# Loading x in four parts, and two changes in the order of TensorE's waits, in a fused attention and feed-forward kernel

### Which function is being tuned?

```
x:   4 sequences of 2048 tokens, 512 wide                (float32)
xn = layernorm(x)
q, k, v = xn @ w_qkv.T, in 16 heads of 32
phi(z) = exp(z @ rf.T / 8 - |z|)                         (64 random features)
kv[f, d] = sum over tokens of phi(k)[f] * v[d]
s  = (phi(q) @ kv) / (phi(q) . sum of phi(k) + 1e-6) @ w_out.T + b_out
h  = layernorm(gelu(xn @ ternary(W_fc).T)) * ln_w + ln_b
g  = silu(h @ ternary(W_proj).T)
out = x + s * g
```

### Which lines change?

Three things are changed. A tile of x is loaded by four transfers of 256 KB in place of one of 1024 KB, and each waits only until its own 128-token row of the buffer has been split; the wait on `x_in` counts four transfers. In the key and value tile that follows a feed-forward stage, the first two groups of values no longer wait for `p_free`; they still wait for `a_yb`, which counts the feed-forward results read from the same banks. In the first query tile of each sequence, the matrix products of the first query features are issued ahead of the square sums of the queries and of one group of the next query projection.

```diff
             def load_x(m):
 
                 src = snap(sp, m % (B * TB))
-                sp.wait_ge(ln_lo, 4 * m)
-                sp.dma_start(xln, x_v[ds(src, 1)].rearrange("a p s d -> p (a s) d")).then_inc(x_in, 16)
+                for s in range(SUB):
+                    sp.wait_ge(ln_lo, 4 * m + s - 3)
+                    sp.dma_start(xln[:, s, :], x_v[ds(src, 1), :, s, :].rearrange("a p d -> p (a d)")).then_inc(x_in, 16)
...
-            def project_v(u, off, s, low=None):
-
-                pe.wait_ge(p_free, u + 4 + s + 1)
+            def project_v(u, off, s, low=None, waits=True):
+
+                if waits:
+                    pe.wait_ge(p_free, u + 4 + s + 1)
                 o = proj[s % 2][:, :]
...
+                q_features(f, qk0, 0)
                 square_sums(32 * b + 16, 8 * b + 4)
                 fill(0)
-                q_features(f, qk0, 0)
                 fill(1)
                 norms_T(4 * b, b)
...
                 for s in range(2):
                     if after_ffn:
                         pe.wait_ge(a_yb, 4 * n + s + 1)
-                    project_v(u, off, s)
+                    project_v(u, off, s, waits=not after_ffn)
...
             def x_stats(m):
-                dve.wait_ge(x_in, 16 * m + 16)
+                dve.wait_ge(x_in, 64 * m + 16)
```

### What does the profiler show before the change?

One profiled execution on the slowest core, in us unless ns is written; L12 is line 12 of the kernel. 1 busy time (PEld: TensorE's weight loads), 2 busy tenths in 40 slices (PEclk: granted clock), 3 DMA queues, 4 the chain that ended last, 5 costly groups with the idle time before them and its releaser, 6 DMA issues. The chain is left out here.

```text
span 2020.6 us, 40062 instructions
## 1 busy us (share of the span) xinstructions
PE 1958.6 (97%) x13765; PEld 917.5 (45%) x13765; DVE 1527.6 (76%) x2777; ACT 1056.7 (52%) x1779; POOL 435.8 (22%) x422
## 2 busy tenths in 40 slices
PE   6979999999999999999999999999999999999997
PEld 3544334444455433444455534444445653344443
DVE  6877775688977676588887687568888768657889
ACT  5675434555555443455555553455555544345554
POOL 3342000022344100012244310002225330000221
PEclk9999999999999999999999999999999999999998
DMA  5220000011111000001111000001101100000112
GB/s 185 85 105 1 1 1 11 11 52 42 42 55 41 1 1 11 0 21 62 37 38 58 27 1 1 12 0 63 35 33 59 48 7 1 1 11 11 34 39 73
DMA packets 33404, 66.58 MB, mean 33 GB/s; under 512 B 3190, under 2 KB 3324, under 8 KB 32764
## 3 DMA queue, kind: packets, MB, share of 16 engines
q1 hardware_dynamic: 33276, 64.89, 9.6%
HBM read 48.10 MB, written 16.78 MB: 32 GB/s over the span
## 5 line engine op out<-in xcount | busy, mean ns | idle before, releaser
L855 ACT ACTIVATE arena<-bank 128x512 f32<-128x512 f32 (+1 forms) x600 | 345.7, 594 | 314.0 <-PE bank L407 289.0
L407 PE MATMUL bank<-wpj,arena 128*128 (+1 forms) x2048 | 485.0, 379 | 3.0 <-ACT xat L855 1.5
L407 PE MATMUL bank<-xT,wfc 128*128 (+1 forms) x2048 | 482.0, 379 | 0.0
L407 PE MATMUL bank<-xT,wqkv 128*128 128x512 f16 (+1 forms) x1536 | 353.4, 383 | 5.0 <-DVE arena L1505 2.5
L855 ACT ACTIVATE arena<-arena,wn 128x512 f16<-128x512 f32 x256 | 184.8, 722 | 291.2 <-PE bank L407 288.3
L407 PEld LDWEIGHTS bank<-wpj,arena 128*128 128x128 f16 x2048 | 195.5, 98 | 254.1 <-ACT xat L855 18.4
L407 PEld LDWEIGHTS bank<-xT,wfc 128*128 (+1 forms) x2048 | 198.9, 98 | 241.9 <-issue 4.0
L1694 DVE SCALAR_TENSOR_TENSOR arena<-arena,wn 128x512 f16<-128x512 f32 x255 | 207.5, 814 | 133.8 <-ACT arena L855 128.6
L407 PEld LDWEIGHTS bank<-xT,wqkv 128*128 128x128 f16 x1536 | 144.8, 98 | 198.2 <-issue 28.0
L1703 DVE TENSOR_TENSOR arena<-arena 128x512 f32<-128x512 f32 x239 | 212.4, 889 | 0.0
L1240 POOL TENSOR_TENSOR xat<-xat,S (+1 forms) x60 | 88.4, 1473 | 438.8 <-DVE xat L1748 438.8
(11 more groups left out here) (189 smaller groups left out, 2199.5 us busy)
## 6 DMA issues: line engine op xcount, KB each, us to landing
S<-in_L_attn_x SPq DMA_DIRECT2D x17, 1024.0 KB, 5.4
out<-xat SPq DMA_DIRECT2D x64, 256.0 KB, 2.0
kvb<-in_L_attn_x SPq DMA_DIRECT2D x62, 256.0 KB, 2.6
S<-in_L_attn_w_qkv SPq DMA_DIRECT2D x3, 1024.0 KB, 7.4
S<-in_L_ffn_W_fc SPq DMA_DIRECT2D x3, 1024.0 KB, 4.8
S<-in_L_ffn_W_proj SPq DMA_DIRECT2D x3, 1024.0 KB, 5.3
xat<-in_L_attn_w_out SPq DMA_DIRECT2D x1, 1024.0 KB, 11.8
xat<-in_L_ffn_W_fc SPq DMA_DIRECT2D x1, 1024.0 KB, 4.7
```

What stands on the lines that cost most here:

```text
L407: return nc.tensor.matmul(o, lhsT, rhs, start=start, stop=stop, skip_group_check=True, **kw)
L855: return nc.scalar.activation(o, i, f, **kw)
```

### What were the times without the change?

| | us |
|---|---|
| median of 3 runs | 2022.27 (2021.3 to 2027.63) |
| the profiled execution, its own time | 2022.4 |
| its span in the profile | 2020.6 |
| TensorE (PE) busy | 1958.6 (97%) |
| VectorE (DVE) busy | 1527.6 (76%) |
| ScalarE (ACT) busy | 1056.7 (52%) |
| GpSimd (POOL) busy | 435.8 (22%) |

### What did the forecast say?

TensorE was taken to bound the kernel, so only idle time could come back: 2.4 (values) + 1.0 (load) + 0.3 (setup) + 1.6 (query features) = 5.3 us, from 2022.3 to 2017.0 us, range 2013.5 to 2020.5.

### Faster or slower?

The kernel needs nearly the same time, 0.22% less.

| | before | after |
|---|---|---|
| median, 20 runs each (us) | 2024.65 (2021.3 to 2028.24) | 2020.18 (2017.82 to 2022.71) |
| ratio, 95% interval | | 0.9978 (0.9972 to 0.9984) |
| span of the profiled execution (us) | 2020.6 | 2017.8 |
| TensorE busy (us) | 1958.6 | 1955.1 |

The kernel is 4.5 us faster; by the interval, 3.2 to 5.7 us. The single runs of a kernel lie 5 to 7 us apart, so one pair of profiles, here 2.8 us apart, says little of the total, but shows each wait.

What follows compares the result with a forecast made beforehand.

Steps and rivals of the forecast that it cites:

- What bounds the kernel: TensorE, busy 1958.6 of 2020.6 us, runs in order; only idle time that no later wait takes up comes back.
- Values without the ring's wait: After three feed-forward stages the second value group's 0.79 us wait for VectorE's last key split goes: 2.4 us back.
- The load in four parts: In the tile behind each feed-forward stage, x landing sooner cuts VectorE's wait: 0.35 us, three times, 1.0 us saved.
- The load in the setup stage: In the setup stage the parts of x queue behind a weight load, so only 0.3 us is saved.
- Query features first: First query features moved into the wait for the last square: 0.3 us in three sequences, 0.8 in the first, together 1.6.
- The strongest way to slower: Four issues delay x's last quarter and output rows; TensorE waits 1 us more in twelve tiles: about 2029 us, chance 0.04.

Runs made afterwards that it cites:

- the first four experiments: Values alone, load in parts alone, query features alone, and values with query features, each against the kernel before: 2023.3, 2023.85, 2021.28 and 2021.02 us.

### Why was the prediction right in its sum and wrong in its parts?

The prediction gave 2017.0 us from 2022.3, 5.3 us less, with 0.26%; measured were 4.5 us less, 0.22%, from 2024.65 to 2020.18 us. The main cause is the order of the first query features, which alone took the kernel from 2024.06 to 2021.28 us (ratio 0.9987, interval 0.9978 to 0.9997), in part by time saved ahead of later work and in part by a higher granted clock of TensorE. That the sum came near is luck: the values and the load were counted at 3.4 us and gave 1.0, and the clock, worth some 2 us, had no term. The absolute time of 2020.18 us lies 3.2 us above the 2017.0 forecast, just inside the range that ended at 2020.5, as the kernel before took 2024.65 us over twenty runs and not the 2022.27 of the first three.

**What bounds the kernel, "the change can give back only pieces of its idle time": right in the bound, too narrow in the rest.** TensorE is busy 97% of the span before and after, and a saving counted where its later work started sooner. But its named waits add up to 46.3 us before and 46.7 after while its busy time fell from 1958.6 to 1955.1 us: part of the gain is in blocks that are no longer interrupted, part in the clock.

**Values without the ring's wait, 2.4 us, "what follows on TensorE does not hang on it": right up to the next tile.** TensorE ran ahead by 0.94, 0.93 and 0.99 us, rather more than the 0.79 us of each wait, since the two blocks of 2.75 us ran as one of 5.34. The prediction also saw that the wait on x would then grow by as much.

**The load in four parts, "x landing about 1 us sooner or more absorbs nearly all of it": this is the step that failed.** From the start of GpSimd's last split of a row to VectorE's first use of x it took 7.8, 6.9 and 6.7 us before, 6.6, 7.4 and 7.1 us with the values alone, and 6.7, 7.3 and 6.9 us with the full change: on average 7.1, 7.0 and 7.0. In the full change the parts gained nothing here, and the queue of SyncE had reached them only when the last row was nearly free. An output store and a row load stand ahead of them, waiting for GpSimd's finished row. They were then issued one after another in 1.87 us (0.4 to 0.5 us each), the first about 1 us before a whole transfer would have gone and the last about 0.5 us after. That split is in turn ordered by VectorE's roots and an output row on GpSimd, so it does not move when TensorE gets further ahead: in the third sequence TensorE's next block began 3.0 us earlier than before and that split 2.0 us. So the values and the load together, counted at 3.4 us, gave 1.0 us. That the place in the queue cost the gain is shown: with the four parts put ahead of that store and that load, VectorE's wait for x went, TensorE kept 3.6 us, and the kernel took 2016.57 us against 2024.76; with a single transfer put there, 2020.59 us, and TensorE kept 0.9 us.

Two things go beyond this. With the load in parts as the only change x was there 6.0 and 6.1 us after that split in two of the three stages (6.9 and 6.7 before), where TensorE had no wait to give back; why the same four transfers, issued in the same 1.9 us, took up to 1.3 us longer in the full change is not shown. And in the tiles further on, where the four parts went up to 14 us apart, VectorE's waits for x of up to 0.2 us went too, but TensorE had not felt them.

On a transfer's price the Trainium skill ("DMA: Bandwidth & Descriptors", Anatomy of one DMA) gives a fixed cost of about 2.0 us and the bytes at 436 GB/s, fitted on GpSimd's own path. That makes 2.6 us for 256 KB as an estimate, and the parts that went apart from each other landed in 2.6 us (median); it makes 4.4 us for 1024 KB, where the trace before had 5.7 and 6.6 us at this place, and the measurement decides.

**The load in the setup stage, 0.3 us: not borne out.** In the full change x was used no sooner than before (136.34 us against 136.30) though TensorE was 0.5 us ahead until then, so 0.55 us was lost; over all traces VectorE's wait there is 2.35 to 3.36 us with a single transfer and 2.68 to 3.38 us with four parts, so no gain is shown, and the loss not for certain.

**Query features first, 1.6 us: the mechanism was right, the size in the first sequence was not.** In the later sequences the move saved 0.38, 0.38 and 0.34 us where 0.3 each was said, and for the reason given: the transposes of the key-value sums now wait 0.61 us for VectorE. In the first sequence "the whole block of about 0.8 us should be saved" overlooked that the same sums hold it too (0.62 us of wait there in the full change): with that edit alone 0.52 us was saved, 1.7 us in all.

**What the terms leave is mostly TensorE's clock, for which the prediction had no term.** Outside the clock the traces show about 1.0 us from the values and the load together, 1.1 from the query features in the later sequences, 0.5 from them in the first, less the unsettled 0.5 in the setup stage: 2.1 us. The times show 4.5 (3.2 to 5.7). The mean granted clock of each execution is on record, to a thousandth, and says where the rest is. The kernel before is given here by the 31 executions beside the first four experiments (median 2024.06 us):

| | executions | mean granted clock | mean time of those with 0.993 or 0.994, us |
|---|---|---|---|
| before | 31 | 0.9925 | 2022.8 (14) |
| values alone | 10 | 0.9923 | 2022.7 (3) |
| load in parts alone | 10 | 0.9930 | 2022.9 (7) |
| query features first, alone | 10 | 0.9935 | 2021.0 (9) |
| values and query features | 10 | 0.9931 | 2020.6 (8) |
| full change | 20 | 0.9935 | 2020.4 (17) |
| values and query features, x whole but issued earlier | 10 | 0.9934 | 2020.3 (9) |
| full change with the parts issued earlier | 4 | 0.9940 | 2016.5 (4) |

Between executions of nearly the same clock the full change is 2.4 us shorter and the query features alone 1.8 us, close to the 2.1 and 1.7 us of the traces. The remainder, about 2 us, goes with the clock: 0.0009 of 2022 us is 1.9 us, an estimate, as the mean also counts the last microseconds, when TensorE has little to do. And the clock goes with the query features: in the kernels that have them first, 6 of 54 executions had a mean of 0.992 or less, in those that do not (with 13 more executions of the kernel before) 35 of 64.

The traces show a place where it happens. At the first query tile of the first sequence TensorE waited 2.20 us ahead of the square sums; with the features in that gap it waited 1.45. Timelines of TensorE, before and after:

```profile
186.06 0.95 PE L407 MATMUL bank<-heads,arena 128*128 128x4 f16 x32 [2.20 <-DVE arena L1511]
186.88 4.44 PE L407 MATMUL bank<-xT,wqkv 128*128 128x512 f16 x12
...
187.51 0.95 PE L408 MATMUL bank<-heads,arena 128*128 128x4 f16 x32 [1.45 <-DVE arena L1513]
188.32 5.34 PE L408 MATMUL bank<-xT,wqkv 128*128 128x512 f16 x24
...
194.50 0.58 PE L570 MATMUL bank<-ident,kvs 33*64 33x33 f32 x16 [0.62 <-DVE kvs L1563]
```

The windows of 149 to 162 and 182 to 200 us (busy time of each engine, then the granted clock, DMA share and GB/s), two rows before and two after:

```profile
149.00:162.00 13.00, 12.76 (x101) 6.27 (x102) 8.71 (x24) 7.91 (x9) 1.97 (x3) 0.87 0.01 1
...
182.00:200.00 18.00, 14.96 (x138) 7.08 (x140) 14.29 (x33) 5.44 (x11) 1.25 (x3) 0.91 0.00 1
...
149.00:162.00 13.00, 12.73 (x94) 6.04 (x94) 7.43 (x20) 7.80 (x8) 2.01 (x3) 0.75 0.00 0
...
182.00:200.00 18.00, 14.36 (x166) 7.46 (x162) 16.19 (x36) 6.69 (x12) 2.29 (x3) 1.00 0.01 2
```

At 182 to 200 us every trace without the moved features has a stretch at 1.2 GHz: mean clock 0.91 before, 0.81 with the values alone and with the load alone. Of five traces with them four have none (1.00) and one has it (0.91, the features alone). Before, the block of 12 products took 4.44 us in that stretch where it takes 2.75 at 2.4 GHz, 1.7 us more. On the other side the wait for the weights' mean at 149 us, 3.91 us of idle time before and after, was followed by a longer stretch at 1.2 GHz in the full change (0.75 against 0.87), so in this pair of profiles the two about cancel; the gain by the clock is seen in the many executions and not in the pair. What decides from run to run how long such a stretch is, is not shown.

**The strongest way to slower** was a loss in each of twelve tiles through the four issues. Nothing of it is to be seen: with the load in four parts as the only change the kernel took 2023.85 us against 2024.06 (ratio 0.9998, 0.9988 to 1.0008).

### What carries over to other kernels?

A wait that is taken away on the busiest engine is worth only what the next engine in line can follow: look up who orders the next input and whether that chain moves too; here it did not, and two thirds of the gain went. A transfer cut in parts starts no sooner than its place in the issuing engine's queue lets it, so before it is cut, see in that queue's timeline what stands ahead of it; where the parts then go out one right after another, it was not their own waits that held them. When a block is moved into a gap, check the second wait behind it: of a block of 0.8 us, 0.4 were kept. And when the differences are a few tenths of a percent, read the granted clock of every execution beside its time: here it held about 2 of the 4.5 us, and a single pair of profiles did not show them.

### What was not expected of the hardware?

In the full change the four 256 KB transfers, issued within 1.87 us, took longer in two of three stages than the single one of 1024 KB: from the first issue to VectorE's use 6.5, 7.1 and 6.7 us, where the single one took 6.6, 5.7 and 5.5 us before. With the load in parts as the only change it was 6.7, 5.6 and 5.6 us, so the longer time is not a fixed price of four parts. In the rates (mean GB/s in 40 equal slices of 566 to 580 us, before and after; the row load is in them too) they do not hold the rate that the single transfer held:

```profile
GB/s 0 0 0 0 47 0 0 0 0 0 0 0 351 380 170 257 334 29 105 88 176 363 427 404 404 410 392 217 18 0 12 6 0 0 0 0 0 0 0 117
...
GB/s 0 47 0 0 0 0 0 0 0 0 246 386 269 222 234 269 351 263 298 398 316 404 392 357 70 29 23 12 0 0 0 0 0 0 0 293 380 164 193 380
```

After the change it is at 222 to 269 GB/s in six of the slices, where the single transfer stood at 363 to 427 for six slices in a row. Where x was used also scattered by up to 1.1 us between stages that are alike (7.8, 6.9 and 6.7 us before), which alone is worth several tenths of a microsecond to TensorE: with only the query features moved, 0.64 us of lead was lost at one such tile.
